# One graph layer with a residual norm on one core: the order of the last pairs and gathers, the last degree, two gathers into a spent buffer, own rows ahead

**Trace summary.** The page is one execution under the profiler, slowest core; times in us unless marked ns, Lnnn a source line. Parts: engine busy times, 40 slices in busy tenths (PEclk is TensorE's granted clock), DMA queues, the critical chain, the costliest instruction groups (busy, mean ns, idle before and its releaser), DMA issues.

```text
span 287.7 us, 3031 instructions
## 1 busy us (share of the span) xinstructions
PE 168.7 (59%) x714; PEld 133.4 (46%) x714; DVE 241.6 (84%) x537; ACT 202.2 (70%) x280; POOL 118.0 (41%) x166
## 2 busy tenths in 40 slices
PE   1416335065062999416923998669924899868700
PEld 0304324054042888304812887558713688546400
DVE  0698789999999999995999999788889879955970
ACT  2556877888879798989889668589876447350760
POOL 6001101101062840331152776664767777777300
PEclk9975576565755899875975899986975999989955
DMA  7999999999999999999999999999533336583451
GB/s 224 399 422 417 412 418 420 406 424 419 405 422 404 414 400 412 418 403 412 418 414 403 409 406 398 411 395 405 190 85 97 101 103 185 162 241 109 144 182 42
DMA packets 32330, 93.17 MB, mean 324 GB/s; under 512 B 4019, under 2 KB 16950, under 8 KB 32310
## 3 DMA queue, kind: packets, MB, share of 16 engines
q1 hardware_dynamic: 23094, 76.16, 66.2%
q0 software_dynamic: 4608, 12.59, 14.0%
q10 hardware_dynamic: 4608, 4.20, 4.3%
HBM read 84.54 MB, written 8.39 MB: 323 GB/s over the span
## 4 chain that ended last, share of the span: by engine, by line
DMA 33%; DVE 21%; ACT 13%; issue 12%; PE 9%; POOL 4%; ACTq 2%; SPq 2%; POOLq 0%
DMA s_raw<-in_adj_dram 28%; DVE s_found L595 14%; ACT s_junk L327 7%; DMA s_ring<-rows,s_lane_idx 5%; PE s_bank L460 4%; POOL s_ring L536 4%; PE s_bank L415 3%; SPq L254 2%; ACT s_acc L288 2%; PE s_bank L451 2%; ACTq L294 1%; ACT s_junk L319 1%; DVE s_spread L642 1%; ACT s_acc L345 1%; DVE s_raw L697 1%
## 5 line engine op out<-in xcount | busy, mean ns | idle before, releaser
L595 DVE FIND_INDEX8 s_found<-s_ones,s_raw 128x8 uint32<-128x1416 f32 (+1 forms) x96 | 150.8, 1581 | 0.0
L327 ACT ACTIVATE s_junk<-s_raw 128x4120 bf16<-128x4120 f32 x31 | 112.8, 3638 | 28.3 <-DMA s_raw<-in_adj_dram 28.2
L536 POOL DMA_INDIRECT s_ring<-rows,s_lane_idx x96 | 94.3, 982 | 31.1 <-issue 20.9
L415 PE MATMUL s_bank<-s_weights,s_x_cols 128*128 128x256 f32 x128 | 49.7, 557 | 68.4 <-ACT s_x_cols L281 47.9
L415 PEld LDWEIGHTS s_bank<-s_weights,s_x_cols 128*128 128x128 f32 x128 | 34.7, 283 | 77.7 <-issue 66.2
L451 PE MATMUL s_bank<-s_acc,s_ident 128*128 128x256 f32 x152 | 49.1, 406 | 3.9 <-ACT s_acc L345 3.9
L544 POOL TENSOR_SCALAR s_deg<-s_sums 128x2 f32<-128x2 f32 x15 | 3.3, 220 | 115.1 <-ACT s_junk L327 115.0
L460 PE MATMUL s_bank<-s_ring,s_raw 128*128 128x256 f32 x96 | 30.4, 419 | 15.0 <-DMA s_ring<-rows,s_lane_idx 14.6
L451 PEld LDWEIGHTS s_bank<-s_acc,s_ident 128*128 128x128 f32 x152 | 30.5, 207 | 8.6 <-ACT s_acc L345 4.3
L460 PE MATMUL s_bank<-s_ring,s_spread 128*128 128x256 f32 x96 | 29.3, 395 | 0.0
L460 PEld LDWEIGHTS s_bank<-s_ring,s_raw 128*128 128x128 f32 x96 | 17.2, 200 | 24.8 <-DVE s_raw L642 9.6
(11 more groups left out here) (76 smaller groups left out, 175.1 us busy)
## 6 DMA issues: line engine op xcount, KB each, us to landing
s_raw<-in_adj_dram SPq DMA_DIRECT2D x64, 704.0 KB, 11.7
s_raw<-in_adj_dram SPq DMA_DIRECT2D x32, 640.0 KB, 9.0
s_x_all<-in_x_dram SPq DMA_DIRECT2D x8, 512.0 KB, 12.6
rows<-s_acc ACTq DMA_DIRECT2D x32, 128.0 KB, 7.0
out_dram<-s_raw SPq DMA_DIRECT2D x16, 256.0 KB, 2.3
s_ring<-rows,s_lane_idx POOLq DMA_INDIRECT x96, 4.1
s_weights<-in_L_gnn_weightr_dram SPq DMA_DIRECT2D x1, 256.0 KB, 8.4
s_weights<-in_L_gnn_weightd_dram SPq DMA_DIRECT2D x1, 256.0 KB, 14.3
```

Source lines behind the costliest of these rows:

```text
L327: nc.scalar.activation(junk[:, :], raw[:, t % RAW, :], ACT.Abs, accum_out=sums[:, t:t + 1]).then_inc(sum_ok, 1)
L415: i = nc.tensor.matmul(h_banks[m % 2][:, v * C:(v + 1) * C], x_cols[:, m % 2, v * KC + k, :], weights[:, side, k, :], start=(k == 0), stop ...
L536: nc.gpsimd.indirect_dma_start(rows, None, tables[s], bass.IndirectOffsetOnAxis(ap=lane_idx[:, R * NS + s:R * NS + s + 1], axis=0)).then_i ...
L595: return nc.vector.max_index(found[:, t // BATCH % 2, t % BATCH, s, :], ones[:, 0:K], seg_cols(t, s, K))
```

**Timings so far.**

| what | value |
|---|---|
| time, median of 3 (us) | 289.9 (289.04 to 290.0) |
| profiled execution: time, span (us) | 289.39, 287.7 |
| busy: VectorE, ScalarE, TensorE, GpSimd | 84%, 70%, 59%, 41% |
| last adjacency tile found (VectorE) | 206.7 us into the span |
| granted TensorE clock, mean of the span | 0.78 |

**Task.**

```python
A = adj + jnp.eye(N, dtype=adj.dtype)
deg = A.sum(axis=1)
dinv = jnp.where(deg > 0, jax.lax.rsqrt(deg), 0.0)
A = A * dinv[:, None] * dinv[None, :]
R = x[:SIZE_U] @ weightr            # SIZE_U = 2048
D = x[SIZE_U:] @ weightd
h = jnp.concatenate([R, D], axis=0)
out = leaky_relu(A @ h + bias, 0.01)
return layernorm(x + out, axis=-1)
```

**Modification.** Pairs 14 and 15 get groups of their own at the end; the ring has 32 places instead of 24. Three gathers of tiles 24 to 26 are issued at tile 29, the other four of `ahead` but the last at tile 30 and none at tile 31. The gathers (28, 0) and (28, 1) go to the buffer of tile 30 and stand behind the first in the late queue. VectorE makes the lists of tiles 24 to 27 one segment sooner, and the last lists behind three builds instead of 36; twelve builds and the check of the lists move behind the fifth and sixth pair. ScalarE leaves three stores of the last table rows to SyncE and some copies of sums until after the last degree. TensorE multiplies the own rows of the next pair, both tiles in one matmul, before it waits for that pair's gathers. The last pair is copied, summed, scaled and stored in halves, the first half scaled by VectorE.

```diff
-RING = 24
+RING = 32
-END_GROUPS = ((0, 1, 2, 12), (3, 4, 5, 13), (6, 7, 8, 14), (15, 9), (10,), (11,))
+END_GROUPS = ((0, 1, 2, 12), (3, 4, 5, 6), (7, 8, 9, 13), (10, 11), (14,), (15,))
+AHEAD = 3
+SIDE = ((28, 0), (28, 1))
...
-    order[TILES - 2], order[TILES - 1] = ahead[:BATCH], ahead[BATCH:-1]
-    late = [(R, s) for R in ends for s in lasts[R] if (R, s) not in ahead]
-    late.insert(2, ahead[-1])
+    order[TILES - 3] = ahead[:AHEAD] + order[TILES - 3]
+    order[TILES - 2] = ahead[AHEAD:-1]
+    late = [ahead[-1], *SIDE] + [(R, s) for R in ends for s in lasts[R] if (R, s) not in ahead and (R, s) not in SIDE]
...
# SyncE, behind the loads
+            sp.wait_ge(g_ok, TILES - 2)
+            for t in (TILES - 4, TILES - 3):
+                sp.dma_start(table_rows(t), acc[:, t, :]).then_inc(row_st[PAIRS - 2], 16)
+            sp.wait_ge(g_ok, TILES - 1)
+            sp.dma_start(table_rows(TILES - 2), acc[:, TILES - 2, :]).then_inc(row_st[PAIRS - 1], 16)
...
# ScalarE
-                for R, _ in visits_of(t - 3):
+                for R, _ in [] if t == TILES - 2 else visits_of(t - 3) if t != TILES - 1 else visits_of(t - 4) + visits_of(t - 3):
...
# TensorE
+            own_rows(N_EARLY, 2)
+            for k in range(PAIRS - 1):
+                for n in two(k):
+                    gathered_rows(n)
+                if k < PAIRS - 2:
+                    own_rows(N_EARLY + 2 * k + 2, 2)
+                else:
+                    for n in two(PAIRS - 1):
+                        own_rows(n)
...
# GpSimd
+                if (R, s) in SIDE:
+                    pool.wait_ge(find_ok, TILES - 1)
+                    pool.wait_ge(sum_ok, TILES - 1)
...
             for n, (R, s) in enumerate(LATE):
                 gather(R, s)
-                if n == 1:
+                if n == 3:
                     roots(PAIRS - 1)
...
# VectorE
-                    if t % BATCH == 1 and 0 <= j < BATCHES and s == 2:
+                    if t % BATCH == 1 and 0 <= j < BATCHES and s == (1 if j == BATCHES - 2 else 2):
                         lanes_of(j)
...
-            for k in end_stages:
+            for k in end_stages[:AFTER]:
                 build(stage_segs[k][0])
             lanes_of(BATCHES - 1)
...
-            for k in last_stages:
+            for k in end_stages[AFTER:]:
                 build(stage_segs[k][0])
...
+            def last_sums():
+                k = PAIRS - 1
+                for v in range(2):
+                    zv = z_pair(k, v, 1)
+                    dve.wait_ge(u_ok, k + 1 + v)
+                    then(nc.vector.scalar_tensor_tensor(zv, zv, SLOPE, zv, ALU.mult, ALU.max))
+                    R = ENDS[2 * k + v]
+                    dve.wait_ge(xs_ok, R + 1)
+                    then(nc.vector.tensor_tensor(zv, x_all[:, R, :], zv, ALU.add))
+                    i = nc.vector.bn_stats(stat(k, 6 * v, 6), zv)
+                then(i)
...
                 ending(k)
+                if k == 4:
+                    for n in last_stages:
+                        build(stage_segs[n][0])
+                if k == 5:
+                    check_lists()
...
+            nc.vector.tensor_scalar(z_pair(k, 0, 1), z_pair(k, 0, 1), stat(k, 18), stat(k, 20),
+                                    ALU.mult, ALU.add).then_inc(half_ok, 1)
```

More of the change, by code:

```diff
@@ L36 @@
 X_EARLY = 9
-END_GROUPS = ((0, 1, 2, 12), (3, 4, 5, 13), (6, 7, 8, 14), (15, 9), (10,), (11,))
+END_GROUPS = ((0, 1, 2, 12), (3, 4, 5, 6), (7, 8, 9, 13), (10, 11), (14,), (15,))
+AHEAD = 3
+SIDE = ((28, 0), (28, 1))
+S_FIRST = 36
 def make_plan():
@@ L93, in sparse_path @@
     stage_of = {(R, s): k for k, (R, segs) in enumerate(stage_segs) for s in segs}
-    ringed = [g for now in GATHERS + [LATE] for g in now]
+    ringed = [g for now in GATHERS + [LATE] for g in now if g not in SIDE]
     place = {g: n for n, g in enumerate(ringed)}
@@ L173, in sparse_path @@
     ring_ld = [sem(f"ring_ld{k}") for k in range(RING)]
+    side_ld = [sem(f"side_ld{k}") for k in range(len(SIDE))]
     spread_ok, y_ps, acc_ok, u_ok = sem("spread_ok"), sem("y_ps"), sem("acc_ok"), sem("u_ok")
@@ L177, in sparse_path @@
     stored = [sem(f"stored{k}") for k in range(Z_PAIRS)]
+    half_ok, last_st = sem("half_ok"), sem("last_st")
     link, bad_ok, bad_ps, flag_ok = sem("link"), sem("bad_ok"), sem("bad_ps"), sem("flag_ok")
@@ L196, in y_pair, with bank_place @@
         return y_banks[(N_EARLY + 2 * k) % Y_BUFS // 2][:, :]
+    def bank_place(k):
+        return k + (k == len(stage_segs) - 1)
     def y_ps_of(k):
-        return y_banks[k % Y_BUFS // 2][:, k % 2 * C:(k % 2 + 1) * C]
+        at = bank_place(k)
+        return y_banks[at % Y_BUFS // 2][:, at % 2 * C:(at % 2 + 1) * C]
     def stat(k, n, m=1):
@@ L222, in rows_of @@
     def rows_of(R, s):
+        if (R, s) in SIDE:
+            n = SIDE.index((R, s))
+            first = (len(built) - S_EARLY - TILES) * P + n * C
+            return raw[:, (TILES - 2) % RAW, first:first + C], side_ld[n], 16
         n = place[R, s]
@@ L266, in _ @@
                     load_x(g)
+            sp.wait_ge(g_ok, TILES - 2)
[3 more added lines that the diff above has]
+            sp.dma_start(table_rows(TILES - 2), acc[:, TILES - 2, :]).then_inc(row_st[PAIRS - 1], 16)
             out_v = out.rearrange("(m v p) n -> m p v n", v=2, p=P)
-            for k in range(TILES // 2):
+            for k in range(PAIRS - 1):
                 sp.wait_ge(y_ok, k + 1)
@@ L271, in _ @@
                              z_pair(k).rearrange("p (v n) -> p v n", v=2)).then_inc(stored[k % Z_PAIRS], 16)
-            for k in range(Z_PAIRS):
-                sp.wait_ge(stored[k], 16 * PAIRS // Z_PAIRS)
+            sp.wait_ge(half_ok, 1)
+            sp.dma_start(out_v[ENDS[-1] // 2][:, 0, :], z_pair(PAIRS - 1, 0, 1)).then_inc(last_st, 16)
+            sp.wait_ge(y_ok, PAIRS)
+            sp.dma_start(out_v[ENDS[-1] // 2][:, 1, :], z_pair(PAIRS - 1, 1, 1)).then_inc(last_st, 16)
+            for k in range(PAIRS - Z_PAIRS, PAIRS - 1):
+                sp.wait_ge(stored[k % Z_PAIRS], 16 * (k // Z_PAIRS + 1))
+            sp.wait_ge(stored[(PAIRS - 1) % Z_PAIRS], 16 * (PAIRS // Z_PAIRS - 1))
+            sp.wait_ge(last_st, 32)
         @block.scalar
@@ L292, in store_rows @@
                 act.wait_ge(g_ok, 2 * m + 2)
-                for t in (2 * m, 2 * m + 1):
+                for t in (2 * m, 2 * m + 1)[m // (PAIRS - 1):]:
                     act.dma_start(table_rows(t), acc[:, t, :]).then_inc(row_st[m], 16)
@@ L333, in _ @@
                     turn_out(m + 1)
-                if t % 2 == 0 and 1 <= m <= TILES // 2:
+                if t % 2 == 0 and 1 <= m <= TILES // 2 and m != PAIRS - 1:
                     store_rows(m - 1)
@@ L359, in sums_out, with last_sums_out @@
                 nc.scalar.copy(z_pair(k), y_pair(k)).then_inc(u_ok, 1)
+            def last_sums_out():
+                act.wait_ge(stored[(PAIRS - 1) % Z_PAIRS], 16 * ((PAIRS - 1) // Z_PAIRS))
+                for v in range(2):
+                    n = N_EARLY + 2 * (PAIRS - 1) + v
+                    act.wait_ge(y_ps, n + 1)
+                    nc.scalar.copy(z_pair(PAIRS - 1, v, 1), y_ps_of(n)).then_inc(u_ok, 1)
             def normal(k):
                 act.wait_ge(shift_ok, group_of[k] + 1)
-                for v in range(2):
+                for v in range(k // (PAIRS - 1), 2):
                     i = nc.scalar.activation(z_pair(k, v, 1), z_pair(k, v, 1),
@@ L374, in _ @@
             for k in range(PAIRS):
-                sums_out(k)
+                if k < PAIRS - 1:
+                    sums_out(k)
+                else:
+                    last_sums_out()
                 if k == 1:
@@ L436, in lanes_batch, with own_rows, gathered_rows @@
                 i.then_inc(lane_ps, 1)
-            def add_rows(k):
+            def own_rows(k, n=1):
                 R, segs = stage_segs[k]
-                if k >= Y_BUFS and k % 2 == 0:
-                    if k - Y_BUFS < N_EARLY:
-                        pe.wait_ge(acc_ok, k - Y_BUFS + 2)
+                at = bank_place(k)
+                if at >= Y_BUFS and at % 2 == 0:
+                    if at - Y_BUFS < N_EARLY:
+                        pe.wait_ge(acc_ok, at - Y_BUFS + 2)
                     else:
-                        pe.wait_ge(u_ok, (k - Y_BUFS - N_EARLY) // 2 + 1)
+                        pe.wait_ge(u_ok, (at - Y_BUFS - N_EARLY) // 2 + 1)
                 if k == 0:
                     pe.wait_ge(bias_ld, 16)
[L447 to L455, removed]
+                for m in range(k, k + n):
+                    if earlier[m] >= 0:
+                        pe.wait_ge(acc_ok, earlier[m] + 1)
+                    else:
+                        pe.wait_ge(g_ok, R + m - k + 1)
+                y = y_ps_of(k) if n == 1 else y_pair((k - N_EARLY) // 2)
+                nc.tensor.matmul(y, ident[:, :], acc[:, R:R + n, :].rearrange("p t n -> p (t n)"),
+                                 start=True, stop=False, skip_group_check=True)
```

(82 more changed lines are left out.)

**Predicted.** The prediction took VectorE, not the gathers, as the limit: its end at 221.5 + 47.5 + 4.4 + 1.5 = 274.9, 5 us sooner, plus 0.4 from half-pair stores, gives 289.9 - 5.4 = 284.5 us, range 281.5 to 287.8.

**Outcome.** The kernel now needs 1.4% less time.

| what | before | after |
|---|---|---|
| time, median (us) | 289.63 | 285.26 (284.82 to 286.13) |
| ratio, 95% interval | 1 | 0.9855 [0.9823, 0.9887] |
| profiled execution: time, span (us) | 289.39, 287.7 | 285.56, 284.1 |
| VectorE, first pair to last scale (us) | 223.08 to 279.95 | 224.07 to 276.29 |
| last gather starts (us) | 268.17 | 264.80 |

The change made the kernel faster by 1.45%, some 4.2 us, and the spans differ by 3.6 us.

The account below looks back on a forecast made before the run.

Parts of the forecast that it names:

- VectorE would take back most of what the gathers give: End of the kernel: the gather stream ends 6 to 7 us sooner, but VectorE's last scale only 5 us sooner.
- the added work: VectorE's stretch of pairs: twelve builds and list checks moved in, about 4 us, plus 0.4 for halving the last pair.
- the idle time left beside the root's: VectorE, first pair to last scale: 1 to 2 us idle left of 9.4, counted as 1.5.
- The step that failed: Third segment's gather stream starts 1.5 to 2 us sooner, at about 214.5; VectorE's first pair starts near 221.5.
- starting right after the twelve builds: VectorE before the change: first pair starts at 223.08 us, right after twelve late builds of 2.51 us.
- the slower side: Late queue: last list only at 219.6, stream starts 3 us later, kernel ends at about 291 us; chance of slower 0.06.
- 274.9 us: VectorE's end of the last scale: 221.5 + 47.5 + 4.4 + 1.5 = 274.9, 5 us sooner.
- The forecast for the gathers: GpSimd's late stream: some 38 gathers instead of 42 behind the third table, ending near 262, 6 to 7 us sooner.
- The 1.26: GpSimd's pace in the third segment before the change: (268.17 - 216.41)/41 = 1.26 us per gather.
- VectorE is the limit, not the gathers: End of the kernel: VectorE ends at 274.9 us, while the gather stream ends near 262, so VectorE sets the end.
- The half-pair stores: After the last scale: storing the last pair in halves gives back about 0.4 us.

**Why the prediction was right, and where its terms were off.**

The main cause of the gain: GpSimd's last gather started at 264.80 us instead of 268.17, since 38 gathers instead of 41 stood behind the last table rows, and VectorE, which had waited 9.21 us between its first pair and its last scale for sums that were not there, no longer waited. With only the gathers put back where they were the kernel took 288.15 us, 0.9917 of the time before, and waited for the last pair again; with only the order of the pairs put back it took 286.55 us (0.9873) and had no such wait; with the order (and the longer ring that it needs) alone changed, 288.31 us (0.9937). So some 1.8 of the 4.2 us hang on the gathers in the presence of all else, in intervals that just touch, and about half a microsecond, within the intervals, on the order. The two overlap: the order alone also took away the two longest waits (3.21 and 3.36 us), but then VectorE stood 4.82 us before the last pair. How the rest divides is open: the earlier degree, the longer ring and the halved last pair were not undone one by one. Multiplying own rows ahead is worth nothing that shows: without it the time was 285.66 us.

That VectorE would take back most of what the gathers give was right, and the account closes. From the first pair to the last scale VectorE took 56.87 us before and 52.22 after. Waits of 9.21 us went (0.61 + 0.20 + 1.83 + 3.21 + 3.36); twelve builds and the list check came in, 2.35 + 1.76 = 4.11 us, and the halved last pair took 0.39 us more: 9.21 - 4.50 = 4.71, measured 4.65. The first pair started 0.99 us later, which leaves 3.66 us at the last scale (279.95 to 276.29) and 3.6 in the span. The prediction had put the added work at 4.4 us, and the idle time left beside the root's at 1.5 where it was none.

The step that failed is the start: the prediction let the stream of the third segment begin 1.5 to 2 us sooner and VectorE's first pair at 221.5 us. The stream began 0.45 us sooner (215.96), the first pair at 224.07, a microsecond later than before. The last degree did come 1.5 us sooner (208.90 against 210.40); what the forecast left out lies behind it. The prediction also read the first pair as starting right after the twelve builds, but before the change the first pair's sums had been copied only at 223.05 us, 0.03 before VectorE began with them: taking the builds away frees nothing by itself. Three things were left out.

- The two side gathers, (28, 0) and (28, 1), stand near the head of the queue and wait 1.76 us for the last list. The list was ready at 213.1 us and not, as feared for the slower side, at 219.6; but the first gathers of the third segment stand behind them. Without them that stream could have begun when the last table rows, stored at 211.3 us, had landed: at about 213.7, an estimate from the 2.4 us that such stores of SyncE took in the median. So they cost this start some 2.3 us, and two gathers fewer behind the table save 2.6: by this estimate they gave little; no run leaves out only them.
- The three gathers put into the gap run beside the matrix's last loads, where the DMA engines had no room left (their share was 1.01 from 199 to 203 us, 394 GB/s): VectorE got the last segment at 206.6 us instead of 205.0, and at 205.35 once they were put back. The last lists, and with them the side gathers, come later by about as much (the list at 213.1, and at 211.8 with the gathers put back). The Trainium skill, page "DMA: Bandwidth & Descriptors", section "Issuing engines are not separate DMA queues", says that transfers started by ScalarE, SyncE or GpSimd run on the same 16 DMA engines and interleave. This trace agrees: with the gathers the matrix's last segment is 1.6 us later.
- TensorE now made the sums of step 29 (two row tiles whose four gathers are issued at tile 29) behind the last lists, and ended them at 216.9 us instead of 208.0. ScalarE copies these, and then scales x for 4.88 us, ahead of the first pair's sums in both kernels; its copies came at 216.97 instead of 213.42, and the first pair's copy began at 223.47.

The late start of the first pair cost little by itself. With the first sums copied before the scaling, VectorE began at 221.60 us, but the fourth pair only 0.66 us sooner, because the pairs there come at the pace of the gathers; the time was 284.61 us, 0.9795 of the time before, in an interval that touches the changed kernel's. So the price of the failed step is small, 0.65 us by the medians and 1.7 by the ratios, and idle time that did not occur (1.5 us) covered part of the 2.6 us: 274.9 us was forecast for the last scale, 276.29 measured. That the two errors offset each other is only in part luck: with the early start VectorE did stand idle, 1.96 us at the third and fourth pair, much as the forecast had it.

The forecast for the gathers, 6 to 7 us sooner, was twice the 3.4 us measured: the stream started some 1.5 us later than forecast, and it was 1.32 us from one start to the next (48.84 us / 37) instead of 1.26. The 1.26 was a slip: 41 gathers have 40 steps between them, so the pace before was 51.76 / 40 = 1.29 us. Hence "VectorE is the limit, not the gathers" came true by a narrow margin, and with some luck: the last half pair's sums had been copied at 270.70 us when VectorE came to them at 271.78. With the builds and the check put back ahead of the first pair, into time in which VectorE stood idle anyway, the kernel took 283.25 us (0.9774 of the time before) and VectorE waited 2.49 us for the last gathers.

The half-pair stores were to give back 0.4 us; from the last scale to the end of the span there were 7.75 us before and 7.8 after, so they gave nothing that shows; why is open.

**What to carry to other kernels.**

Where a serial issuer and the engine that consumes its results both run through the tail, find how far each stands behind the other before you take work from one: here the two were about a microsecond apart, so the order changed alone, and the builds put back, each ended in a wait for the last gathers. Work moved "behind" a start belongs into the idle time ahead of that start if there is any: 4.2 us of VectorE's work filled 4.37 us of waiting, and by the traces the last scale then started 1.7 us sooner. And a transfer moved into a gap of its issuer is not moved into a gap of the DMA engines.

**What the runs showed of the hardware.**

TensorE's granted clock followed the change too. One window of the kernel before, and below it those of the changed kernel (busy time and instructions of each engine, granted clock, DMA share, GB/s):

```profile
core 0: us, PE busy (x) PEld busy (x) DVE busy (x) ACT busy (x) POOL busy (x), PEclk, DMA share, GB/s
203.00:207.00 4.00, 4.00 (x21) 3.51 (x20) 3.24 (x5) 3.06 (x9) 3.17 (x5) 1.00 0.63 194
...
199.00:203.00 4.00, 3.86 (x18) 3.04 (x16) 2.82 (x4) 2.73 (x2) 3.09 (x4) 1.00 1.01 394
203.00:207.00 4.00, 0.00 (x0) 0.00 (x0) 2.56 (x5) 4.00 (x7) 3.08 (x5) 1.00 0.73 246
207.00:211.00 4.00, 0.53 (x3) 0.28 (x4) 3.61 (x10) 3.97 (x12) 3.20 (x6) 0.63 0.29 81
211.00:213.00 2.00, 2.00 (x15) 1.82 (x16) 1.64 (x9) 0.24 (x1) 0.59 (x1) 0.50 0.41 113
```

Before the change TensorE was busy through 203 to 207 us and ended the sums of step 29 by 208.0. After it there was nothing to do in that window, and when those sums came, at 211.7 us, the clock stood at 0.50, that is 1.2 of 2.4 GHz, after being full before the pause. Two matmuls of 256 columns then took 1.20 us together, and the same pair 0.59 us at the full clock from 215 us on (TensorE's timeline after the change). This is part of why ScalarE got those sums only at 216.97.

```profile
211.68 1.20 PE L489 MATMUL s_bank<-s_acc,s_ident 128*128 128x256 f32 x2
...
215.05 0.59 PE L489 MATMUL s_bank<-s_acc,s_ident 128*128 128x256 f32 x2
```

The page's median time from issue to landing of the gathers rose from 4.1 to 5.7 us, but the gathers of the tail did not get slower. From 215 us on the median was 3.0 us before and 3.1 after; for those issued from 60 to 185 us, beside the matrix's loads, it was 6.0 in both. Only from 185 to 215 us did it rise, from 4.5 to 5.8, where three more gathers are issued beside the last loads. The page's median runs over all of these, and after the change over fewer of the quick ones.
